# GNN layer stack on one core: side work moved out of the two prologue loops

## The diff under test

The side work stays the same, instruction for instruction, but it is no longer laid between the groups. On TensorE the shift matmuls stood ahead of table group 6 and the transposes ahead of group 12; both now follow the last table group. On VectorE the side work stood behind `compare` 2, 3, 4, 6, 7 and 8; it now stands in one piece ahead of `compare` 0, with its wait for the result of the shift matmuls (`ends_ps_done`). The 14 compares, unrolled before, become a loop of two per turn.

```diff
 # TensorE
             for g in range(NG):
                 h = g % 2
-                if g == 6:
-                    shift_ends()
-                elif g == 12:
-                    turn_conts()
                 pe.wait_ge(xt_in[h], 16 * (g // 2 + 1))
...
                 last_mm.then_inc(ab_done, 1)
+            pe.wait_ge(ends_known, 1)
+            for at, of, n in ((0, m_ends[:, 0, :], MOB), (MOB, m_ends[:, 1, :], MOB),
+                              (2 * MOB, a_ends[:, 0, :], AOB), (2 * MOB + AOB, a_ends[:, 1, :], AOB)):
+                mm(ends_ps[:, at:at + n], shift[:, :], of[:, 0:n], start=True, stop=False)
+                one = mm(ends_ps[:, at:at + n], wrap[:, :], of[:, 1:n + 1], start=False, stop=True)
+            one.then_inc(ends_ps_done, 1)
+            pe.wait_ge(conts_known, 1)
+            nc.tensor.transpose(glob_ps[0:NB, 0:P], m_cont_p[:, 0:NB], ident[:, :])
...
 # VectorE
-            for g in range(NG):
-                compare(g)
-                if g == 2:
-                    ends_of_windows()
-                elif g == 3:
-                    run_mask(m_mask, m_dst, m_ends, MOB, WM)
-                elif g == 4:
-                    run_mask(a_mask, a_dst, a_ends, AOB, WA)
-                elif g == 6:
-                    continuations()
-                elif g == 7:
-                    run_goes_on(m_mask, m_cond, MOB, WM)
-                elif g == 8:
-                    run_goes_on(a_mask, a_cond, AOB, WA)
+            dve.wait_ge(dst_in, 64)
...
+            V.tensor_scalar(m_target[:, :], m_ends[:, 1, 0:MOB], 0.0, None, ALU.max).then_inc(ends_known, 1)
+            note(V.tensor_tensor(m_mask[:, 0:MOB, :], m_dst, over(m_ends[:, 1, 0:MOB], [P, MOB, WM], 2), ALU.is_equal))
+            note(V.tensor_tensor(a_mask[:, 0:AOB, :], a_dst, over(a_ends[:, 1, 0:AOB], [P, AOB, WA], 2), ALU.is_equal))
+            dve.wait_ge(ends_ps_done, 1)
...
+            V.tensor_tensor(a_cont_p, ends_ps[:, 2 * MOB + AOB:2 * (MOB + AOB)], a_ends[:, 1, 0:AOB], ALU.is_equal)\
+                .then_inc(conts_known, 1)
+            count.wait()
+            note(V.tensor_tensor(m_mask[:, 0:MOB, :], m_mask[:, 0:MOB, :], over(m_cond, [P, MOB, WM], 2), ALU.mult))
+            note(V.tensor_tensor(a_mask[:, 0:AOB, :], a_mask[:, 0:AOB, :], over(a_cond, [P, AOB, WA], 2), ALU.mult))
+
+            def compare(i):
+                for h in range(2):
+                    g = i * 2 + h
+                    wait(dve, rows_compared, g)
+                    dve.wait_ge(tile_rows_in[h], i * (16 * GB) + 16 * GB)
+                    link(V.tensor_tensor(is_less, tile_rows[:, h, :, :],
+                                         over(node[:, some(g * GB, GB)], [P, GB, P], 2), ALU.is_lt))
+                    V.tensor_reduce(t[5][:, some(g * GB, GB)], is_less, AX.X, ALU.add).then_inc(rows_compared, 1)
+
+            counted_loop(dve, count, 0, NG // 2, compare)
```

More of the change, by code:

```diff
@@ L785, in _ @@
                 last_mm.then_inc(ab_done, 1)
+            pe.wait_ge(ends_known, 1)
[6 more added lines that the diff above has]
+            nc.tensor.transpose(glob_ps[0:NB, 0:P], m_cont_p[:, 0:NB], ident[:, :])
+            nc.tensor.transpose(glob_ps[0:NB, P:2 * P], m_cont_p[:, NB:2 * NB], ident[:, :])
+            nc.tensor.transpose(glob_ps[0:AOB, 2 * P:3 * P], a_cont_p, ident[:, :]).then_inc(conts_turned, 1)
             pe.wait_ge(first_known, 1)
@@ L1240, in _ @@
             V.tensor_copy(w_2x[F:F + 1, :], glob_ps[F:F + 1, F:2 * F]).then_inc(globals_kept, 1)
[L1242 to L1271, removed]
@@ new lines, in _ @@
+            for of, ends, n, w in ((m_dst, m_ends, MOB, WM), (a_dst, a_ends, AOB, WA)):
+                note(V.tensor_copy(ends[:, 0, 0:n], of[:, :, 0]))
+                note(V.tensor_copy(ends[:, 1, 0:n], of[:, :, w - 1]))
+            count.wait()
+            V.tensor_scalar(m_target[:, :], m_ends[:, 1, 0:MOB], 0.0, None, ALU.max).then_inc(ends_known, 1)
+            note(V.tensor_tensor(m_mask[:, 0:MOB, :], m_dst, over(m_ends[:, 1, 0:MOB], [P, MOB, WM], 2), ALU.is_equal))
+            note(V.tensor_tensor(a_mask[:, 0:AOB, :], a_dst, over(a_ends[:, 1, 0:AOB], [P, AOB, WA], 2), ALU.is_equal))
@@ new lines, in _ @@
+            dve.wait_ge(ends_ps_done, 1)
+            note(V.tensor_tensor(m_cond, ends_ps[:, 0:MOB], m_ends[:, 1, 0:MOB], ALU.is_equal))
+            note(V.tensor_tensor(m_cont_p, ends_ps[:, MOB:2 * MOB], m_ends[:, 1, 0:MOB], ALU.is_equal))
+            note(V.tensor_tensor(a_cond, ends_ps[:, 2 * MOB:2 * MOB + AOB], a_ends[:, 1, 0:AOB], ALU.is_equal))
+            V.tensor_tensor(a_cont_p, ends_ps[:, 2 * MOB + AOB:2 * (MOB + AOB)], a_ends[:, 1, 0:AOB], ALU.is_equal)\
+                .then_inc(conts_known, 1)
```

## The program it belongs to

```python
# gnn 1
msg = relu(concat[x[dst], x[src], edge_attr, u] @ W1 + b1)
agg = segment_sum(msg, dst, N)
x   = layernorm(x + relu(concat[x, agg, u] @ W2 + b2))
# gnn 2, two rounds, each followed by a batchnorm
h   = x @ W + b
agg = segment_sum(h[src] + (edge_attr @ We + be), dst, N) + h
h   = batchnorm(relu(agg) + bias)
x   = layernorm(x + h)
```

## Where the time went without the edit

| what | value |
|---|---|
| median of 3 runs | 7963.09 us |
| profiled execution, its own time | 7969.84 us |
| profiled execution, span | 7968.0 us |
| PE / PEld / DVE / ACT / POOL busy | 77% / 66% / 56% / 26% / 50% of the span |
| chain that ended last, by engine | PE 48%, DVE 18%, issue 12%, POOL 10%, DMA 9% |
| granted TensorE clock, mean | 0.779 |
| one `compare`: TENSOR_TENSOR and TENSOR_REDUCE | 1.09 us each |
| four comparisons of neighbouring windows (DVE) | 106.17 us to about 107.0 us |
| mask products, DVE L1263 | 3.42 us and 3.48 us |

### One profiled run, no edit

The page is one execution under the profiler, slowest core; times in us unless marked ns, Lnnn a source line. Parts: engine busy times, 40 slices in busy tenths (PEclk is TensorE's granted clock), DMA queues, the critical chain, the costliest instruction groups (busy, mean ns, idle before and its releaser), DMA issues.

```text
span 7968.0 us, 166611 instructions
## 1 busy us (share of the span) xinstructions
PE 6112.8 (77%) x60411; PEld 5239.7 (66%) x60411; DVE 4457.9 (56%) x5988; ACT 2089.0 (26%) x5280; POOL 4007.5 (50%) x3983
## 2 busy tenths in 40 slices
PE   3056777777777777777777747779999999999996
PEld 3035555555555555555555546679999999999996
DVE  4058888888888888888888838850011111011113
ACT  1024444444444444444444400000000000000001
POOL 6777777777777777777777754420011110001111
PEclk9986666666666666666666666569999999999998
DMA  5137777777777777777777764459999998999996
GB/s 130 50 108 237 246 237 255 244 239 245 255 244 246 247 242 249 248 249 248 238 243 260 240 177 149 149 187 383 383 360 381 383 382 343 382 360 381 381 385 246
DMA packets 973642, 2113.96 MB, mean 265 GB/s; under 512 B 668464, under 2 KB 758534, under 8 KB 859646
## 3 DMA queue, kind: packets, MB, share of 16 engines
q1 hardware_dynamic: 814200, 1844.92, 62.2%
q0 software_dynamic: 137664, 259.86, 13.7%
q10 hardware_dynamic: 21696, 8.08, 0.6%
HBM read 1457.70 MB, written 654.73 MB: 265 GB/s over the span
## 4 chain that ended last, share of the span: by engine, by line
PE 48%; DVE 18%; issue 12%; POOL 10%; DMA 9%; DVEq 1%; SPq 1%; ACT 0%; POOLq 0%; ACTq 0%
PE psum L954 25%; PE psum L843 10%; DVE edge_area L1346 8%; POOL arena L669 7%; PE psum L818 4%; PE psum L801 4%; DMA arena<-adj 4%; DMA arena<-in_src_steps 2%; POOL arena L683 2%; DMA arena<-b_tab,arena 2%; DVE arena L1337 2%; PE psum L802 2%; DVE edge_area L1351 1%; POOL arena L641 1%; DMA arena<-q_tab,m_window 1%
## 5 line engine op out<-in xcount | busy, mean ns | idle before, releaser
L669 POOL DMA_INDIRECT arena<-b_tab,arena x3125 | 3123.1, 999 | 952.2 <-issue 936.0
L1346 DVE TENSOR_TENSOR edge_area<-psum,arena 128x1024 bf16<-128x1024 f32 x2368 | 2487.2, 1092 | 615.8 <-PE psum L818 615.8
L1082 ACT CAST arena<-psum 128x392 bf16<-128x392 f32 x4736 | 1921.1, 505 | 2120.5 <-PE psum L818 2085.4
L954 PE MATMUL psum<-arena 128*128 128x192 bf16 x29008 | 2449.3, 246 | 28.3 <-DMA arena<-adj 19.7
L954 PEld LDWEIGHTS psum<-arena 128*128 128x128 bf16 x29008 | 2403.3, 98 | 37.4 <-issue 34.4
L818 PE MATMUL psum<-edge_area 64*128 64x98 bf16 x18944 | 1226.1, 241 | 464.8 <-ACT arena L1082 456.2
L801 PE MATMUL psum<-w_edge,arena 96*128 96x288 f32 x1250 | 679.0, 639 | 962.9 <-DVE arena L1337 962.9
L731 POOL DMA_INDIRECT arena<-a_carry,a_carried x196 | 185.0, 944 | 2403.6 <-DVE arena L1536 1374.1
L818 PEld LDWEIGHTS psum<-edge_area 64*128 64x128 bf16 x18944 | 783.0, 110 | 710.9 <-issue 682.4
L1502 DVE TENSOR_REDUCE arena<-psum 128x64 f32<-128x192 f32 x296 | 104.2, 352 | 1695.2 <-PE psum L954 1114.6
L801 PEld LDWEIGHTS psum<-w_edge,arena 96*128 96x128 f32 x1250 | 269.6, 269 | 1040.6 <-issue 1040.6
(11 more groups left out here) (248 smaller groups left out, 3281.1 us busy)
## 6 DMA issues: line engine op xcount, KB each, us to landing
arena<-adj SPq DMA_DIRECT2D x592, 1568.0 KB, 8.8
adj<-arena SPq DMA_DIRECT2D x296, 1568.0 KB
q_tab<-arena SPq DMA_DIRECT2D x312, 480.0 KB
edge_area<-q_tab SPq DMA_DIRECT2D x117, 768.0 KB
arena<-in_edge_t_steps SPq DMA_DIRECT2D x312, 192.0 KB
over_area<-q_tab SPq DMA_DIRECT2D x78, 768.0 KB
arena<-b_tab,arena POOLq DMA_INDIRECT x3125
over_area<-m_cont SPq DMA_DIRECT2D x196, 48.0 KB
```

The lines of the kernel that those rows point to most:

```text
L669: nc.gpsimd.indirect_dma_start(rows[:, us, k, S - 1 - s, :], None, b_tab[:, :], bass.IndirectOffsetOnAxis(ap=index[:, us, 1 - k, s:s + 1], ...
L954: one = mm(psum[:, h, 0:3 * F], ring[:, r, n, :], xs[l][:, k, :], start=(k == 0 and not own), stop=(k == NB - 1))
L1082: copy(stage[:, h2, h, :, column:column + BATCH], psum[:, 2 + 2 * b + h, 0:BATCH * NB].rearrange("p (e n) -> p n e", n=NB)).then_inc(kept, 1)
L1346: one = V.tensor_tensor(to[:, d, :, :], over(lanes, [P, HOT, n], 1), over(code, [P, HOT, n], 2), ALU.is_equal)
```

## Timing with the edit

New time over old: 1.0079, so slower.

The changed kernel takes 8025.56 us (median of 4 runs, 8016.9 to 8028.64; the profiled execution, 8035.52 us, is not among them) beside 7960.53 us (median of 4 runs) for the kernel before; the ratio is 1.0079, with a 95% interval of 1.0061 to 1.0096. It is slower by 65 us. Beside the experiments the kernel before ran 26 times, with a median of 7963.75 us; against that one the changed kernel is slower by 61.8 us.

A forecast was written before the change was run, and what follows sets the result against it. GpSimd's gathers were taken to bound the prologue: restart at 129.7 us plus 107.4 for 84 gathers plus 4.1 puts `first` at 241.2, 67.5 us late, nearly all on the path; predicted 8029 us, range 8015 to 8040.

The forecast's parts named there:

- fill both halves of its ring: Prologue, GpSimd: both ring halves full by about 49.6 us, then a standstill until the first compare ends.
- `first`: Prologue value computed after the last gather: forecast at 241.2 us instead of 173.7, 67.5 us later.
- GpSimd restarted: Prologue: tables to about 115 us, shift matmuls 4.4, comparisons 1.0, mask products 7.0, first compare 2.3; restart about 129.7 us.
- the 84 gathers: GpSimd's gathers of dst rows left after the restart: 107.4 us instead of 119.7, ending at about 237 us.
- the step from the last gather to `first`: End of the prologue: `first` known 4.1 us after the last gather.
- a guess of 2.8 us: TensorE's tables: without matmuls between them and some DMA traffic, they end at about 115 us rather than 117.8.
- The other way to a smaller loss: Prologue: quiet DMA queues finish the tables near 100 us, making the loss some 15 us less; no separate chance given.
- 12.3 us off the 84 gathers: GpSimd in the prologue: four masks that held up one gather each by about 3.1 us no longer do.
- nearly all of the late start: Masks, `b_tab` gathers and edge loop shift with GpSimd and VectorE; nearly all 67.5 us lies on the path.
- The rival: Edge loop, bound by adjacency building, has slack for a late start; kernel stays about 7960 us; chance of same 0.03.
- The loop of compares: VectorE in the prologue: the compare loop's overhead hides in VectorE's idle time.

## Review

### Why the prediction was right

**The direction and the cause.** The prediction was that GpSimd would fill both halves of its ring and then stand still, since VectorE could not compare before matmuls that now stand behind all the tables. The trace after shows that: VectorE waits 54.65 us for the last shift matmul, and GpSimd issues nothing from 48.7 to 126.76 us. This standstill, with the compares held behind that wait, is the main cause of the 65 us. The full loss takes both halves of the change: with VectorE's order alone put back the kernel took 7965.20 us, a ratio of 1.0003 to the kernel before (0.9993 to 1.0012); with TensorE's alone put back it took 7988.93 us, a ratio of 1.0034, so 25 us stayed. With the wait, and the four comparisons and two mask products behind it, moved behind the compares, and all else as changed, it took 7975.12 us instead of 8025.56.

**The size.** `first` was forecast at 241.2 us, 67.5 us late, and came at 236.42, 62.7 us late. Three terms make the 4.8 us: GpSimd restarted 2.9 us earlier than forecast (126.76 instead of 129.7 us), above all because the tables were done at 112.5 and not at 115 us; the 84 gathers took 105.3 and not 107.4 us; and the step from the last gather to `first` was 0.2 us longer. The whole kernel became 65 us longer, where 66 us (8029 us) were forecast. That these two agree to 1 us is in part luck: of the 67.5 us by which `first` was to be late the forecast passed on 66, without a reason for the rest, the measured loss is 2 us above the 62.7 us by which `first` was late, and against a median of 7963.75 us for the kernel before (26 runs instead of 4) it is 61.8 us.

**The tables end earlier.** The matmuls moved away and less DMA traffic were in the sum as a guess of 2.8 us, and the tables gained 5.3 us (117.8 to 112.5). Nearly all of it goes with the silence of the gathers, not with the matmuls moved away: with the same order on TensorE, but VectorE's order put back so that gathers run on, the last table group started at 114.00 us and was done at 117.4 us; with TensorE's order alone put back, where the gathers are silent until 86.77 us, it was done at 112.9 us. The loads of `x` for the tables, issued between 60 and 120 us, landed in 4.1 and 4.2 us (median) in the two kernels with a long silence, in 4.8 us before, and in 4.5 to 5.2 us in the other three. That the gathers' traffic is what slows them fits this, but no run changed the traffic alone. The other way to a smaller loss that was forecast, tables done near 100 us, did not come about.

**What the masks hold up.** The prediction took 12.3 us off the 84 gathers, because the masks no longer meet them. They took 119.7 us before and 105.3 after, 14.4 us less: the four masks held one gather each, 12.5 us in all, and most of the rest are the compares, which in the kernel before caught a gather now and then (one at 144.08 us took 1.79 us instead of 0.94). After the change only one gather was caught that way. The gain is bought with the standstill, during which the masks meet nothing.

The Trainium skill's page "SBUF — State Buffer", in "SBUF: two separate sides", says that VectorE and GpSimd share one port pair as "an exclusive lock, not a bandwidth split", which a VectorE instruction with two SBUF inputs takes against a GpSimd instruction that reads SBUF; whichever starts first has it for its whole instruction. The traces agree in one direction: a gather issued during a mask instruction of 3.42 or 3.48 us, which has two inputs, ended about 0.81 us after the mask. In the other direction they differ, and the measurement decides: a compare begun 0.04 us after a gather took its usual 1.09 us.

**The loss passes through.** The forecast was that nearly all of the late start reaches the end, as nothing in the first cycle of the edge loop can run ahead of GpSimd. The first window gather starts 62.9 us late in the changed kernel and 25.2 us late with TensorE's order put back; the times are 65.0 and 25.2 us longer. The rival, that the edge loop has slack for a late start and the time stays near 7960 us, did not come about.

**The loop of compares.** It was taken to be free, and no cost of it shows: with the loop and TensorE's order as changed and all of VectorE's side work moved behind the compares, the kernel took 7965.73 us, a ratio of 1.0001 (0.9991 to 1.0010). In the loop the second instruction of a compare (TENSOR_REDUCE) starts 1.21 us after the first (TENSOR_TENSOR) instead of 1.12, inside time in which VectorE waits anyway.

### What to carry to other kernels

An engine works through its instructions in order (compare 0 ran at 45.16 us in the kernel before, and at 124.28 us behind the wait), so a wait put ahead of a loop that frees a ring stops the producer of that ring as soon as the ring is full, even if the loop doesn't need what is waited for. Ask for each wait what stands behind it on its engine and who is fed by that, and put it behind as much of the feeding work as the ring's depth and its own users allow: with the same late matmuls, the side work and its wait in one piece ahead of the 14 compares cost 65 us; laid between the compares, with the wait behind seven of them, they cost nothing that can be measured. Work that is cheap on an idle engine can still cost its neighbour: look also at what the other engine was doing at the time.

### What the runs showed of the hardware

- A TENSOR_TENSOR on VectorE with both inputs in SBUF holds a GpSimd gather that starts 0.1 us or more into it; the gather ends about 0.81 us after it. Compare 1 of the changed kernel ran from 126.53 to 127.62 us, and the gather begun at 126.76 ended at 128.43. The TENSOR_REDUCEs do not hold it: the one at 138.72 us and the gather begun at 138.72 took 1.09 and 0.94 us. Nor does a gather in progress hold VectorE: the compare at 137.51 us, begun 0.04 us after a gather, took its usual 1.09 us. The most that the six traces show is 0.04 us: the few compares that took 1.10 to 1.13 us began within 0.03 us of a gather's start. I had not expected that the hold is so one-sided. VectorE's and GpSimd's lines of the changed kernel:

```profile
126.53 1.09 DVE L1258 TENSOR_TENSOR arena<-arena,node 128x896 f32<-128x896 int32 x1
...
137.51 1.09 DVE L1258 TENSOR_TENSOR arena<-arena,node 128x896 f32<-128x896 int32 x1 [8.78 <-DMA arena<-in_dst_rows,tile_of]
138.72 1.09 DVE L1260 TENSOR_REDUCE t<-arena 128x896 f32 x1
```

```profile
126.76 1.67 POOL L641 DMA_INDIRECT arena<-in_dst_rows,tile_of  x1 [78.04 <-DVE t L1260]
...
137.47 0.94 POOL L641 DMA_INDIRECT arena<-in_dst_rows,tile_of  x1 [0.30 <-issue]
138.72 0.94 POOL L641 DMA_INDIRECT arena<-in_dst_rows,tile_of  x1 [0.30 <-issue]
```

- Moving the masks elsewhere is not enough to win: with all masks behind the compares `first` came 11.7 us earlier and the first window gather only 1.4 us.
- ScalarE spent 23.04 us and 6.61 us on issuing two DMAs of dst in pieces of 16 and 64 numbers, and so, after 1.28 us for loading its function table, copied the first group of the tables at 51.18 us, with a matmul result ready since about 37 us. In the kernel before the two took 22.11 us and 6.33 us. The timeline of ScalarE after shows it (ACTq is ScalarE's queue side):

```profile
18.42 23.04 ACTq L1040 DMA_DIRECT2D arena<-in_dst_rows  x1
...
43.19 6.61 ACTq L1045 DMA_DIRECT2D arena<-in_dst_rows  x1
...
51.18 0.53 ACT L1056 COPY edge_area<-psum 128x448 f32<-128x448 f32 x1
```
